# Front of an adaptive-norm block with linear attention and experts: statistics per step, narrow projections, decays in two halves

## The diff under test

x is loaded in four groups with semaphores of their own, and the statistics are taken per step with a variance instruction and a power on GpSimd. The first loads of ScalarE's queue are only those that the first steps need. In the projection loop the gate projection of width 128 becomes one of width 8 beside the 16 decay columns (32 in all, one product of 128 columns per chunk, features on partitions); its second factor is multiplied after the loop, eight products of 512 columns. Key and value tokens share two banks. Sigmoids of gates and decays become tanh with scaling. The decays are prepared, stored and turned in two halves, the first half inside the projection loop. The norms of the keys of step 0 are taken apart, by a power on GpSimd. Output weights and router weights are made during attention step 0, whose parts are written out one by one on each engine. One semaphore counts the four decay loads of a step, each of 32 partitions with 8 KB. Only 12 blocks of zero rows at the end of the sorted buffer are written in the front; eight more stores, one block behind each expert's last row, are issued by ScalarE when the counts are known.

```diff
...
-        aa, aTz, aS, efT = Qx[1][:, 0:W], Qx[1][:, W:2 * W], Qx[1][:, 2 * W:3 * W], Qx[1][:, 3 * W:4 * W]
-        tdm = vp[:, 0:U * NC]
...
+        xn = [Qx[1][:, m * W:(m + 1) * W] for m in range(2)]
+        hT = [Qx[1][:, (2 + m) * W:(3 + m) * W] for m in range(2)]
+        ksq = [vx[1][:, m * W:(m + 1) * W] for m in range(2)]
+        spare = [vx[1][:, (2 + m) * W:(3 + m) * W] for m in range(2)]
+        wmods = ws(4 * W, 6 * D)
+        cbc = ws(6 * W, B * P).rearrange("p (b w) -> p b w", b=B)
+        aT, efT = [o1, o2], [onT, xn2]
+        aS, tdm = Sc[1][:, 0:W], Sc[1][:, W:W + U * NC // 2]
...
+        X_GROUPS = ((0, 1), (1, 2), (2, 4), (4, NT))
+        FIRST, REST = 5, 7
         @block.sync
         def _(sp):
...
+            for g, (lo, hi) in enumerate(X_GROUPS):
+                for b in range(B):
+                    sp.dma_start(xs[b * C:(b + 1) * C, lo:hi].rearrange("p n (c d) -> p (n c) d", c=NC),
+                                 x_v[b, :, lo * NC:hi * NC]).then_inc(S(f"x_in{g}"), 16)
             sp.wait_ge(S("zeros_ready"), 1)
...
+            sp.dma_start(sorted_rows[E * CAP:HROWS, :].rearrange("(r p) w -> p r w", p=P),
+                         zero_rows[:, :].unsqueeze(1).to_broadcast([P, TAIL, RW])).then_inc(S("rows_zeroed"), 16)
             sp.dma_start(gam[:, 0], gamma.partition_broadcast(P)).then_inc(S("gam_in"), 16)
             sp.dma_start(gam[:, 1], beta.partition_broadcast(P)).then_inc(S("gam_in"), 16)
...
+            def store_decays(j):
+                sp.wait_ge(S("aTz_ready"), j + 1)
+                for c in range(NC):
+                    at = c * FU + HD
+                    sp.dma_start(a_rows[c, j * U // 2:(j + 1) * U // 2].rearrange("u (h i) -> h u i", i=C),
+                                 aT[j][at:at + H].rearrange("p (u i) -> p u i", i=C)).then_inc(S("a_stored"), 16)
+                sp.wait_ge(S("a_stored"), 16 * NC * (j + 1))
+            def load_decays(n):
+                wait(sp, S("PV_done"), n - 1)
+                for c in range(NC):
+                    sp.dma_start(ab_of[n % 2][c * C:(c + 1) * C], a_rows[c, n * B:(n + 1) * B].rearrange("u w -> (u w)").partition_broadcast(C)).then_inc(S(f"a_in{n % 2}"), 16)
+            store_decays(0)
+            load_decays(0)
+            sp.wait_ge(S("mod_done"), 1)
+            load_decays(1)
+            store_decays(1)
+            for n in range(2, NT):
+                if n == 6:
                     sp.wait_ge(S("vp_ready"), NT // 2)
                     sp.wait_ge(S("kd_ready"), NT // 2)
                     sp.dma_start(w2s.rearrange("p (e c d) -> p e c d", e=E, c=FC), w2.rearrange("e (c p) d -> p e c d", p=P)).then_inc(S("w2_in"), 16)
-                wait(sp, S("PV_done"), n - 1)
-                sp.dma_start(ab[t % 8], a_rows[n, b].unsqueeze(1).to_broadcast([NC, C, W])).then_inc(S(f"a_in{t % 8}"), 16)
+                load_decays(n)
...
+            sp.wait_ge(S("rows_zeroed"), 16 * (E + 1))
...
             act.dma_start(cs[:, :], c_t).then_inc(S("cond_in"), 16)
...
+            act.dma_start(wmods[:, 0:2 * D], wmod[:, 0:2 * D]).then_inc(S("cond_in"), 16)
+            for dst, src in ((ct[:, 0:P], consts[:, 0:P]), (wqs[:, :], wq_t), (wks[:, :], wk_t), (wtok[:, :], wkv_t), (wfu[:, :], wfu_t)):
+                act.dma_start(dst, src).then_inc(S("w_first"), 16)
             act.wait_ge(S("cond_in"), 32)
             nc.scalar.activation(csil[:, :], cs[:, :], ACT.Silu).then_inc(S("csil_ready"), 1)
...
+            for dst, src in ((wmods[:, 2 * D:6 * D], wmod[:, 2 * D:6 * D]), (ct[:, P:CONST_N], consts[:, P:CONST_N]), (wg2s[:, :], wg2_spread), (wos[:, :], wo_t),
+                             (lnws[:, :], lnw), (wgs[:, :], wg), (bgs[:, :], bg.partition_broadcast(P))):
+                act.dma_start(dst, src).then_inc(S("w_rest"), 16)
             def a_step(n):
+                act.wait_ge(S("fu_done"), n + 1)
+                nc.scalar.activation(fz[:, n], ps[1][:, 0:P], ACT.Copy).then_inc(S("fu_evac"), 1)
                 act.wait_ge(S("q_done"), n + 1)
-                nc.scalar.activation(step_view(qT, n), ps[2][:, :], ACT.Silu).then_inc(S("q_evac"), 1)
+                nc.scalar.activation(qT[:, n], ps[2][:, :], ACT.Silu).then_inc(S("q_evac"), 1)
                 act.wait_ge(S("k_done"), n + 1)
...
+                nc.scalar.activation(kT[:, n], ps[3][:, :], ACT.Silu).then_inc(S("k_evac"), 1)
+                for j in range(2):
+                    act.wait_ge(S("tok_done"), n * 2 + j + 1)
+                    nc.scalar.activation(kv[:, n, 2 * j:2 * j + 2].rearrange("p b w -> p (b w)"), ps[4 + j][:, :], ACT.Silu).then_inc(S("kv_evac"), 1)
+            def decay_gates(j):
+                act.wait_ge(S("fu_evac"), (j + 1) * NT // 2)
+                nc.scalar.activation(aT[j], fz[:, j * NT // 2:(j + 1) * NT // 2].rearrange("p n w -> p (n w)"), ACT.Tanh, scale=0.5).then_inc(S("a_ready"), 1)
+            def gates(n):
+                act.wait_ge(S("gate_done"), n + 1)
+                nc.scalar.activation(gz[:, n], ps[2 * (n % 2)][:, :], ACT.Tanh, scale=0.5).then_inc(S("gate_ready"), 1)
+            def keep_decays(j, bank):
+                act.wait_ge(S("ef_done"), j + 1)
+                half = NT // 2
+                for c in range(NC):
+                    last = nc.scalar.activation(ef[:, :].rearrange("p (n g c s) -> p c n g s", n=NT, g=G, c=NC)[:, c, j * half:(j + 1) * half],
+                                                bank[0][:, :].rearrange("p (n c k) -> p c n k", n=half, c=NC)[:, c, :, HD:HD + H].rearrange("p n (g s) -> p n g s", g=G), ACT.Copy)
+                last.then_inc(S("ef_ready"), 1)
+                act.wait_ge(S("td_done"), j + 1)
...
+            a_step(0)
+            a_step(1)
+            act.wait_ge(S("mod_done"), 1)
+            nc.scalar.activation(ga[:, :, :].rearrange("p b w -> p (b w)"), ps[6][:, :], ACT.Copy)
+            nc.scalar.activation(modT[:, 2:4, :].rearrange("p j b -> p (j b)"), ps[7][:, 3 * P:3 * P + 2 * B], ACT.Copy)
+            nc.scalar.activation(mod[:, :, :].rearrange("p j w -> p (j w)"), ps[7][:, 0:3 * P], ACT.Copy).then_inc(S("mod_evac"), 1)
+            spread_q(0, 0, 2)
+            a_step(2)
+            spread_q(0, 2, 4)
+            a_step(3)
+            decay_gates(0)
+            for n in range(4, NT - 1):
+                a_step(n)
             spread_values(0)
-            act.wait_ge(S("td_ready"), 1)
+            keep_decays(0, ps[6:8])
             act.wait_ge(S("slots_zeroed"), 2)
             spread_decay(0)
-            act_step(0, A=False)
+            a_step(NT - 1)
+            decay_gates(1)
+            gates(0)
+            gates(1)
+            take_updates(0)
+            gates(2)
+            gates(3)
+            spread_q(1, 0, 2)
+            gates(4)
+            gates(5)
+            spread_q(1, 2, 4)
+            gates(6)
+            gates(7)
+            act.wait_ge(S("kss_floored"), 2)
+            rest = rk[:, B * H:U * H]
+            nc.scalar.activation(rest, rest, ACT.Sqrt).then_inc(S("kn_ready"), 1)
+            spread_decay(1)
+            spread_values(1)
+            keep_decays(1, (ps[0], ps[2]))
...
+            act.wait_ge(S("end_ready"), 1)
+            for e in range(E):
+                row = act.value_load(end_row[0:1, e:e + 1], min_val=0, max_val=E * CAP - P)
+                act.dma_start(sorted_rows[bass.ds(row, P), :], zero_rows[:, :]).then_inc(S("rows_zeroed"), 16)
...
+            def transposes(n):
+                wait(pe, S("xn_ready"), n * B + B)
+                wait(pe, S("hT_ready"), n * B)
+                for b in range(B):
+                    last = nc.tensor.transpose(ps[0][:, b * P:(b + 1) * P], xn[n % 2][:, b * P:(b + 1) * P], ident)
+                last.then_inc(S("xT_done"), 1)
+            def projections(n):
+                h = hT[n % 2]
+                pe.wait_ge(S("hT_ready"), (n + 1) * B)
+                wait(pe, S("fu_evac"), n)
+                for c in range(NC):
+                    last = nc.tensor.matmul(ps[1][c * FU:(c + 1) * FU, 0:P], wfu[:, :], h.rearrange("p (b c i) -> p c b i", b=B, c=NC)[:, c], start=True, stop=True)
+                last.then_inc(S("fu_done"), 1)
+                wait(pe, S("q_evac"), n)
+                nc.tensor.matmul(ps[2][:, :], wqs[:, :], h, start=True, stop=True).then_inc(S("q_done"), 1)
+                wait(pe, S("k_evac"), n)
+                nc.tensor.matmul(ps[3][:, :], wks[:, :], h, start=True, stop=True).then_inc(S("k_done"), 1)
+                for j in range(2):
+                    wait(pe, S("kv_evac"), 2 * (n - 1) + j + 1)
+                    for b in range(2):
+                        at = (2 * j + b) * P
+                        last = nc.tensor.matmul(ps[4 + j][:, b * 2 * P:(b + 1) * 2 * P], h[:, at:at + P], wtok[:, :], start=True, stop=True)
+                    last.then_inc(S("tok_done"), 1)
+            def turn_decays(j, bank):
+                pe.wait_ge(S("efT_ready"), j + 1)
```

(251 more changed lines are left out.)

317 lines of the change are left out of this document (50 added, 267 removed).

## What the kernel has to compute

```python
mod = silu(c) @ wmod                      # sa, ca, ga, sb, cb, gb
ga = sign(ga) * max(abs(ga), 0.25); gb likewise
h = layernorm(x) * (1 + ca) + sa
q, k, v = silu(h @ Wq.T), silu(h @ Wk.T), silu(h @ Wv.T)      # by head
f = log_sigmoid(h @ Wf.T)                                     # decay per head
k = k / max(norm(k), 1e-12)
S = exp(f) * S + outer(k, v); o = q @ S                       # scan over the tokens
gate = sigmoid(h @ Wg1.T @ Wg2.T)
o = layernorm(o * gate) * ln_w
x = x + ga * (o @ Wo.T)
h = layernorm(x) * (1 + cb) + sb
w = softmax(h @ Wg + bg); keep the top 2, normalized
y = sum of w[e] * (gelu(h @ W1[e] + b1[e]) @ W2[e] + b2[e])
x = x + gb * (layernorm(y) * gamma + beta)
```

## The kernel as it stood

| what | value |
|---|---|
| time, median of 3 runs | 521.13 us (520.56 to 521.54) |
| profiled execution | 519.4 us, span 517.4 us |
| busy: PE, DVE, ACT, POOL | 322.4, 359.0, 248.8, 204.5 us |
| core's mean granted TensorE clock | 0.768 |
| DMA | 55.40 MB, of which the zero rows 3 x 5980 KB |

### One profiled run, no edit

How to read it: one execution, slowest core, us unless ns; L and a number is a source line. 1 busy time by engine, 2 the same in 40 slices (tenths; PEclk the granted TensorE clock), 3 DMA queues, 4 the chain that set the end, 5 groups by cost and what they waited for, 6 DMA issues and landing times.

```text
span 517.4 us, 16620 instructions
## 1 busy us (share of the span) xinstructions
PE 322.4 (62%) x5629; PEld 255.6 (49%) x5630; DVE 359.0 (69%) x1207; ACT 248.8 (48%) x464; POOL 204.5 (40%) x191
## 2 busy tenths in 40 slices
PE   1599982137475674775752098888889989992000
PEld 1344431025354453554541088788788888882000
DVE  0776649256999998997987266666666666661996
ACT  1234456324555464455312245555556565561773
POOL 0022120011176686765766525545544443442000
PEclk9999995555665675555755589999999999997555
DMA  8799920220121235318201111212112211223943
GB/s 206 267 380 380 380 74 13 78 93 33 55 103 52 100 116 176 120 46 233 88 33 33 44 40 56 56 47 56 48 54 57 59 51 56 54 55 78 221 107 82
DMA packets 49938, 55.40 MB, mean 107 GB/s; under 512 B 9277, under 2 KB 32592, under 8 KB 49888
## 3 DMA queue, kind: packets, MB, share of 16 engines
q1 hardware_dynamic: 43920, 45.08, 29.1%
q0 software_dynamic: 4352, 8.47, 5.2%
q10 hardware_dynamic: 1616, 1.17, 0.8%
HBM read 25.50 MB, written 29.71 MB: 107 GB/s over the span
## 4 chain that ended last, share of the span: by engine, by line
PE 28%; DVE 26%; DMA 21%; issue 17%; SPq 3%; POOL 2%; ACT 2%; DVEq 1%; ACTq 0%; POOLq 0%
DMA work<-sorted_rows 12%; PE ps L769 7%; DMA work<-a_rows 7%; PE ps4x L579 3%; PE ps L761 2%; DVE work L1208 2%; PE ps4x L582 2%; DVE work L977 2%; DVE work L1016 2%; DVE work L1250 2%; PE ps L687 2%; PE ps L659 2%; PE ps L573 2%; PE ps L575 1%; PE ps4x L671 1%
## 5 line engine op out<-in xcount | busy, mean ns | idle before, releaser
L1380 POOL DMA_INDIRECT y_rows<-work x72 | 70.9, 985 | 97.1 <-DVE work L1223 91.8
L1336 POOL DMA_INDIRECT sorted_rows<-h2x,pos x64 | 72.5, 1133 | 28.5 <-issue 17.1
L769 PE MATMUL ps<-work,gz 128*128 128x128 f32 x576 | 80.5, 284 | 0.1
L776 PE MATMUL ps4x<-kv,work 128*128 x576 | 77.4, 277 | 0.9 <-ACT work L504 0.9
L504 ACT ACTIVATE work<-work 128x512 f32<-128x512 f32 x72 | 45.4, 630 | 67.0 <-DVE work L1218 43.6
L1218 DVE TENSOR_TENSOR work<-ps,gz 128x512 f32<-128x512 f32 x72 | 49.7, 690 | 38.6 <-PE ps L769 37.2
L769 PEld LDWEIGHTS ps<-work,gz 128*128 128x128 f32 x576 | 71.2, 195 | 2.2 <-issue 0.3
L776 PEld LDWEIGHTS ps4x<-kv,work 128*128 128x128 f32 x576 | 70.0, 192 | 1.5 <-issue 1.5
L499 ACT ACTIVATE gz<-qk 128x644 f32 x72 | 53.2, 740 | 13.9 <-issue 10.1
L977 DVE TENSOR_TENSOR_SCAN work<-work,diag 128x512 f32<-128x512 f32 x32 | 39.2, 1225 | 15.2 <-DMA work<-a_rows 15.2
L761 PE MATMUL ps<-ct,work 128*128 128x128 f32 x72 | 22.1, 307 | 34.3 <-DMA work<-sorted_rows 34.2
(11 more groups left out here) (199 smaller groups left out, 696.9 us busy)
## 6 DMA issues: line engine op xcount, KB each, us to landing
sorted_rows<-zero_rows SPq DMA_DIRECT2D x3, 5980.0 KB, 34.7
work<-a_rows SPq DMA_DIRECT2D x32, 256.0 KB
work<-sorted_rows SPq DMA_DIRECT2D x72, 65.0 KB, 1.8
qk<-y_rows SPq DMA_DIRECT2D x32, 128.0 KB, 4.5
xs<-in_x SPq DMA_DIRECT2D x32, 64.0 KB, 3.6
qk<-in_w SPq DMA_DIRECT2D x1, 2048.0 KB, 14.0
out_x<-xs SPq DMA_DIRECT2D x32, 64.0 KB, 1.8
y_rows<-work POOLq DMA_INDIRECT x72, 2.3
```

The costliest lines, as they stand in the source:

```text
L769: last = nc.tensor.matmul(ps[2 + m][:, c * P:(c + 1) * P], w1e[m4][:, c * P:(c + 1) * P], xTe[m], start=True, stop=True)
L776: last = nc.tensor.matmul(ps[4 + m][:, 0:P], ge[m][:, c * P:(c + 1) * P], w2s[:, bass.ds(e * F + c * P, P)], start=(c == 0), stop=(c == FC ...
L1336: nc.gpsimd.indirect_dma_start(sorted_rows, bass.IndirectOffsetOnAxis(ap=pos[q % 2][:, k * B + b:k * B + b + 1], axis=0), h2x[q % 2][:, b, ...
L1380: nc.gpsimd.indirect_dma_start(y_rows, bass.IndirectOffsetOnAxis(ap=idy[m].bitcast(I32), axis=0), ye[m], None, bounds_check=bound, oob_is_ ...
```

## Forecast, written ahead of the run

TensorE was taken to bound the kernel until the projections end, then fixed work running almost in series. Start, loop and remaining VectorE work gain 29 us, less 2 us for zero-row stores: 521 - 27 gives 494 us, between 481 and 509.

## Measured

New time over old: 0.959, so faster.

The changed kernel takes 501.18 us (median of 4 runs, 498.02 to 501.58) against 521.34 us before: ratio 0.959 (95% interval 0.9563 to 0.9618), 20 us faster.

The account below looks back on a forecast made before the run.

Parts of the forecast that it names:

- That the end moves by what this point moves: Steady attention steps, routing and expert blocks stay nearly unchanged, so the end gains what VectorE's take-up of step 0 gains.
- strongest way to the other side: Attention steps: first scan waits for all four decay loads; six steps stall some 9 us each, near 548 us; slower 0.05.
- the sum: Start, loop and remaining VectorE work together: step 0 taken up near 91.5 us instead of 120.75, 29 us gained.
- The point itself: VectorE takes up the results of attention step 0 near 91.5 us instead of 120.75.
- The first projection: Kernel start: statistics per step let transposes begin about 10 us sooner; weight loads and modulation products leave 5 us.
- The end of the loop: Projection loop: TensorE free near 65 us, where its last products ended near 76 us before.
- the loop's own work: Projection loop: VectorE free near 59 us, at 5.6 us a step plus 3 us for first-half decays.
- The remainder: Between loop and next attention step: VectorE has about 28 us of work left, with 4 us of waits.
- The narrow gate: Projection loop: 256 small products (14.5 us) leave; TensorE about 5 us, VectorE 5.6 us a step; about 2 us gained.
- own two gains of 5 and 2 us: 5 us from the earlier first projection, about 2 us from the shorter projection loop.
- The eight late stores of zero rows: Behind the last count, before rows are read back: eight zero-row stores cost 2 us.
- A clock that falls in the loop: Thinner projection loop: a falling clock would cost up to 15 us; no chance of its own given.

## Looking back

### Why the prediction held in its time, and the steps in which it missed

The forecast was 494 us (481 to 509); the kernel took 501.18 us instead of 521.34 us. Faster, by 20 us instead of 27.

**Main cause of the gain: work that stood in series before the second attention step now overlaps with the projections.** VectorE takes up the results of attention step 0 at 95.2 us instead of 120.7 us, 25.6 us sooner, with nearly the same busy time of TensorE and VectorE (under 2 us less of each in the whole execution). Three single edits, each undoing one part, show what carries it. With the first half's decays prepared and sent through DRAM behind the projection loop again, the kernel gained 5.0 us instead of 20.2: this part alone is needed for 15 us. With the 16 small gate and decay products a step put back into the projection loop it gained 11.0 us, and with the statistics held until all of x had landed 11.4 us. The three losses make 33 us (15.1, 9.2 and 8.7), more than the 20 gained, so they are not shares that add up: all three move the same point, the run with the statistics held begins its first projection at 31.1 us, later than the 25.3 us of the kernel before, and the run with the small products has a wait of 1.6 us of its own.

**That the end moves by what this point moves: missed.** The prediction took the attention steps to be nearly unchanged. They nearly were, in work: VectorE is busy 19.2 to 19.7 us in most of them, before and after. But from step 0 to step 7 they took 151.0 us instead of 146.0, since VectorE waited 10.5 us for the decay loads in six of them instead of 4.6 us. The prediction knew the loads as its strongest way to the other side and priced it at 9 us a step, by the pace of the old loads (2.6 us for one, 98 GB/s); the new loads ran, all queues together, at 235 GB/s from 140 to 143 us, and 0.3 us came in step 0 and 1.4 to 2.8 us in the next five. Its reason, that a step's first scan now waits for four loads, did not stand alone: loading batch by batch again, with a semaphore each, changed nothing (500.9 us, waits 10.3 us). With batch by batch loads the cause is where the decays lie in DRAM: with the four chunks of a batch 2 KB apart instead of 64 KB, and nothing else changed against that run, the loads mostly kept to 89 to 109 GB/s where they had fallen to between 34 and 61 for some 3 us, the waits fell to 3.5 us, the stretch from step 0 to step 7 from 151.0 to 144.4 us, and the kernel took 493.2 us. All five kernels measured with the chunks 64 KB apart wait 10.0 to 11.2 us there; the two with them side by side wait 4.6 and 3.5 us. The 493.2 us are 8 us below the change as it was made, and close to the 494 us that the prediction gave for steps left as they were; that it is so close is in part luck, as step 0 was taken up at 97.2 us there and not at the 91.5 us that the sum had. The changed kernel itself loads a step whole, and its first scan waits for all four loads. Whether those loads too suffer from the distance was not tried with that form kept; that load form and layout together cost the 8 us is shown, and not what the form would cost with the chunks side by side.

Two places of the Trainium skill bear on this. The Trainium skill's page "DMA: Bandwidth & Descriptors", section "Latency and other measured facts", has copies of 128 partitions of 16 KiB between DRAM tensors run at 207 GB/s with a row pitch of 512 KiB, at 164 with 2 MiB and at 103 with 4 and 8 MiB, and at 214 with 4 MiB padded by 4 KiB. Here the rate fell to about half for a while at 64 KB, with four rows read 32 times each: a fall of the same kind at a pitch eight times smaller than the smallest of those, and no run here shows whether it has the same reason. The Trainium skill's page "DMA: Bandwidth & Descriptors", section "Rules for kernel authors", says that a load with an outermost dimension below 16 uses no more than that many DMA engines. The trace agrees: the loads with four chunks outermost ran at 98 GB/s with a share of 0.26 of the 16 engines (100 to 106 us before the change), and with loads of 32 partitions outermost all queues together moved 190 GB/s with 0.76 (139 to 145 us after it).

**The point itself, 91.5 us forecast, 95.2 us measured.** The first projection was put 5 us sooner; it came at 20.2 instead of 25.3 us. The end of the loop was put at 65 us and came at 65.2. VectorE was done with the loop's own work at 56.4 us, where 59 us were forecast. The remainder was undersized: 28 us of work with 4 us of waits were forecast, and it was 29 us of work with 9.6 us of waits: 1.7 and 4.1 us for GpSimd's squares, 1.6 us for scores and 2.2 us before the step. The wait of 4.1 us goes back in part to ScalarE, which spreads values and decays from 61.2 to 65.4 us before it takes the last projections, so that GpSimd gets the last keys at 67.6 us. TensorE ends the last token products only at 65.2 us, and ScalarE and GpSimd take 0.6 and 1.0 us for theirs, so an estimate from these numbers leaves ScalarE's order no more than about 1.7 us of the 4.1. The wait of 1.7 us goes back to GpSimd itself, where four powers of 2.9 to 3.0 us each for the first step's key norms stand between the squares; TensorE's wait of 2.4 us at 42.8 us is theirs too, since the power for the next step's deviations came behind one of them. This is read from the timelines and was not tried.

**The gain in the loop.** The narrow gate was given 2 us, by taking 5.6 us a step for VectorE; this term was too small. The loop, from the first product of q to the last token products, shortened by 5.4 us (50.5 to 45.1), and putting the small products back moved the take-up by 11.9 us. A step without waits takes 4.4 us on TensorE, and 6.7 us with the small products back, so these (16 a step, 14.5 us over the 8 steps, 32 rows a step in the profile, which has two for each) are not hidden. That the end of the loop was forecast right, at 65 us, is luck: the prediction's own two gains of 5 and 2 us before it give 69 from 76.

**The eight late stores of zero rows.** 2 us were taken off for them. They were issued from 263.8 to 271.6 us, and the last row scattered by GpSimd landed at 274.1 us, after them; they did not set the read-back. From that landing to the first expert product it took 5.1 us instead of 4.5. Of the 2.4 us lost behind the last attention step most lies later, among the expert blocks, and stays unexplained.

**A clock that falls in the loop** was given up to 15 us as a danger, and it came for a short time. The granted clock was at its upper level, 1.00 (2.4 GHz), up to 55.8 us, at 0.50 (1.2 GHz) from 55.9 to 59.3 us, and at 1.00 again behind that; before the change it was 1.00 from 32 to 76 us. TensorE had waited 1.8 us just before that step's transposes at 54.3 us, and was busy 0.83 of the time from 26 to 57 us, against 0.98 from 32 to 76 us before. The products of q, k and the tokens of that step took 5.4 us from first to last, and 3.7 us in the step at 36.7 us: about 1.7 us in the chain that ends the loop at 65.2 us, and part of what the 91.5 us lacked.

### What to carry to other kernels

A serial stretch between two phases is shortened most by starting its longest chain, here sigmoid, scan, store to DRAM and load back, inside the phase before it, where other engines set the pace; size that chain and not only the busy time of its engine. When a scratch tensor in DRAM gets a new order of dimensions, treat its loads as changed even where their size is the same: look at their rate in the slices just behind their issue, and at the wait of their first reader. An engine that is lightly used (GpSimd here) can delay two others when a slow instruction for a later need stands in front of a quick one for an earlier need; here that is read from the timelines alone.

### What the runs showed of the hardware that was not expected

- The same 256 KB load, four rows of 2 KB each copied to 32 partitions, moved 89 to 109 GB/s in most slices with the rows side by side in DRAM, and 34 to 61 GB/s for some 3 us with them 64 KB apart, in 0.3 us slices of two executions that differ in the addresses alone, behind the issue of each of six steps' loads with the rows apart and of none with them side by side. It does not last over all the loads of a step: the later ones of the same step ran at 89 to 116 GB/s between the other queue's peaks.
- A power of 128x16 elements on GpSimd took 2.9 to 3.0 us, one of 128x4 elements 1.0 us, and a product of 128x512 elements mostly 1.04 us there.
- The first 512-column product of q, with its two passes, took 2.08 us at 20.2 us, and 1.13 us from 27 us on; with the front held back it began at 31.1 us and took 1.12 us. The granted clock was 1.00 in all three stretches (19.6 to 22.2, 27 to 29 and 31 to 33 us), so these rows do not tell what held the first ones back. The product of k took 1.92 us at 22.1 us, where the granted clock reads 1.00, and 1.92 us at 56.5 us, where it reads 0.50.
